# A 256-step recurrence with its weights as two scaled fp16 parts, and two set-up chains in other places

### What is the reference?

```python
def _L2_ffn_ref(x, U_i, V_i, b_i, U_f, V_f, b_f, U_c, V_c, b_c, U_o, V_o, b_o):
    ...
    def step(carry, xs):
        h, c = carry
        xi_t, xf_t, xg_t, xo_t = xs
        i_t = jax.nn.sigmoid(xi_t + h @ V_i)
        f_t = jax.nn.sigmoid(xf_t + h @ V_f)
        g_t = jnp.tanh(xg_t + h @ V_c)
        o_t = jax.nn.sigmoid(xo_t + h @ V_o)
        c_new = h * c + i_t * g_t
        h_new = o_t * jnp.tanh(c_new)
        return ((h_new, c_new), h_new)
    (_, _), hs = lax.scan(step, (h0, c0), (xi, xf, xg, xo))
...
    t = t + _L2_attn_ref(_ln_t(t), ...)
    t = t + _L2_ffn_ref(_ln_t(t), ...)
    t = t + _L3_attn_ref(_ln_t(t), ...)
    t = t + _L3_ffn_ref(_ln_t(t), ...)
```

### What was edited?

The recurrent weights are divided by a power of two taken from their largest value, multiplied by 4096 and split in two fp16 parts; h1 meets both in six matmuls, h2 the first in three. The input weights and the bias are scaled alike, and the two tanh of a step undo it with a scale that ScalarE holds in a register. The largest value is found in slice attention: VectorE reduces the weights, and two DMAs (column to DRAM, then spread to all partitions) bring it to every partition. The third normalisation makes the scale on VectorE and all set-up of the recurrence on Pool. The expert scale's reduction and two like DMAs go to the fourth normalisation, and the rest of its chain to the head of sigmoid attention.

```diff
--- before.py
+++ after.py
...
@@ -43,6 +43,8 @@
 E = 16
 HID = 128
 XSCALE = 2.0 ** 10
+VSCALE = 2.0 ** 12
+HSCALE = 2.0 ** 12
 
 
...
@@ -1230,6 +1233,19 @@
                 dve.wait_ge(s["centred"], t + 1)
                 dve.tensor_copy(dev[:, t // GT, t % GT, :], bank[CENTRE[t % 2]][:]).then_inc(s["copied"], 1)
 
+            def recurrent_scale():
+                r = m.rscale
+                dve.tensor_reduce(r[:, 0:1], m.vall[:], AXX, ALU.max).then_inc(s["top_step"], 1)
+                dve.wait_ge(s["top_step"], 1)
+                dve.tensor_scalar(r[:, 0:1], r[:, 0:1], 2.0 ** -20, None, ALU.max).then_inc(s["top_step"], 1)
+                dve.wait_ge(s["top_step"], 2)
+                bits = r[:, 0:1].bitcast(mybir.dt.int32)
+                dve.tensor_scalar(bits, bits, 0x7F800000, None, ALU.bitwise_and).then_inc(s["top_step"], 1)
+                dve.wait_ge(s["top_step"], 3)
+                dve.reciprocal(r[:, 1:2], r[:, 0:1]).then_inc(s["top_step"], 1)
+                dve.tensor_scalar(r[:, 2:3], r[:, 0:1], 1.0 / (VSCALE * HSCALE), None, ALU.mult)\
+                   .then_inc(s["top_step"], 1)
+
             def invert(i):
                 dve.wait_ge(s["std_ready"], i + 1)
                 dve.reciprocal(inv[:, i, :], std[:, i, :]).then_inc(s["inv_ready"], 1)
@@ -1241,6 +1257,10 @@
                     dve.tensor_tensor(out_view(i, q), bank[SPREAD[i][q]].rearrange("p (k n) -> p k n", k=GT),
                                       dev[:, i, :, q * P:(q + 1) * P], ALU.mult).then_inc(s["xn_ready"], 1)
 
+            if prefix == "ln3":
+                recurrent_scale()
+            if prefix == "ln4":
+                dve.tensor_reduce(m.etop[:], m.wtop[:], AXX, ALU.max).then_inc(s["top_step"], 1)
             for t in range(GT + 2):
                 copy(t)
             invert(0)
@@ -1250,6 +1270,44 @@
             invert(1)
             scale(0, range(2, 4))
             scale(1, range(4))
+
+        if prefix == "ln3":
+            @block.gpsimd
+            def _(pool):
+                pool.memset(m.terms[:], 0.0).then_inc(s["cleared"], 1)
+                pool.memset(m.cells[:], 0.0).then_inc(s["cleared"], 1)
+                pool.memset(m.h_unscale[:], 1.0 / HSCALE).then_inc(s["cleared"], 1)
+                pool.memset(m.h1[:], 0.0).then_inc(s["cleared"], 1)
+                pool.memset(m.h2[:], 0.0).then_inc(s["cleared"], 1)
+                pool.memset(m.xn_steps[:, COLS:], 0.0).then_inc(s["cleared"], 1)
+                pool.wait_ge(s["cleared"], 1)
+                pool.memset(m.factors.rearrange("p (b k) -> p b k", k=3)[:, :, 1], 1.0).then_inc(s["cleared"], 1)
+                pool.memset(m.addends.rearrange("p (b k) -> p b k", k=3)[:, :, 0], 1.0).then_inc(s["cleared"], 1)
+                pool.wait_ge(s["top_step"], 5)
+                for g, n in enumerate("gio"):
+                    half = 1.0 if n == "g" else 0.5
+                    pool.tensor_scalar(m.vs[:, g, :], p[f"v_{n}"], m.rscale[:, 1:2], half * VSCALE, ALU.mult, ALU.mult)\
+                        .then_inc(s["scaled"], 1)
+                    pool.tensor_scalar(m.u[:, g, :], p[f"u_{n}"], m.rscale[:, 1:2], half * VSCALE * HSCALE,
+                                       ALU.mult, ALU.mult).then_inc(s["halves"], 1)
+                pool.tensor_scalar(m.ls_bias[0:3, :], p["lstm_b"][0:3, :], p["lstm_half"][0:3, :], VSCALE * HSCALE,
+                                   ALU.mult, ALU.mult).then_inc(s["halves"], 1)
+                pool.wait_ge(s["halves"], 4)
+                pool.tensor_scalar(m.ls_bias[0:3, :], m.ls_bias[0:3, :], m.rscale[0:3, 1:2], None, ALU.mult)\
+                    .then_inc(s["halves"], 1)
+                pool.wait_ge(s["scaled"], 3)
+                pool.tensor_copy(m.vh[:], m.vs[:]).then_inc(s["scaled"], 1)
+                pool.wait_ge(s["scaled"], 4)
+                pool.tensor_tensor(m.vl[:], m.vs[:], m.vh[:], ALU.subtract).then_inc(s["scaled"], 1)
+
+        if prefix == "ln4":
+            @block.sync
+            def _(sp):
+                sp.wait_ge(s["top_step"], 1)
+                sp.dma_start(m.vrow.rearrange("o p -> p o"), m.etop[:]).then_inc(s["top_stored"], 16)
+                sp.wait_ge(s["top_stored"], 16)
+                sp.dma_start(m.vall[:], m.vrow.broadcast_to([P, P])).then_inc(s["top_landed"], 16)
+                sp.wait_ge(s["top_landed"], 16)
 
 
...
@@ -1447,6 +1505,7 @@
                 dve.sem_inc(s[n], start)
             dve.tensor_scalar(b_slice[:], p["b_slice"], LOG_NEG_LOG_EPS, None, ALU.subtract).then_inc(s["bs_ready"], 1)
             dve.memset(temp[:], 0.0).then_inc(s["bs_ready"], 1)
+            dve.tensor_reduce(m.vtop[:], m.recurrent, AXX, ALU.max, apply_absolute_value=True).then_inc(s["v_top"], 1)
             dve.wait_ge(s["bs_ready"], 2)
 
             def step(t, k, ahead, first, second, third):
@@ -1551,6 +1610,14 @@
 
             run(dve, step)
 
+        @block.sync
+        def _(sp):
+            sp.wait_ge(s["v_top"], 1)
+            sp.dma_start(m.vrow.rearrange("o p -> p o"), m.vtop[:]).then_inc(s["v_stored"], 16)
+            sp.wait_ge(s["v_stored"], 16)
+            sp.dma_start(m.vall[:], m.vrow.broadcast_to([P, P])).then_inc(s["v_landed"], 16)
+            sp.wait_ge(s["v_landed"], 16)
+
         @block.gpsimd
         def _(pool):
...
@@ -1569,33 +1636,24 @@
     p = m.par
     STEPS = 8
     CH = STEPS * HB
-    SC = 2.0 ** 12
+    SC = HSCALE
     with ExitStack() as c:
         def sb(name, shape, dt=F32):
             return c.enter_context(nc.sbuf_tensor(f"ls_{name}", shape, dt))
 
         xn = m.xn_steps
         hs = sb("hs", [P, 2 * STEPS, HB])
-        hx, unscale = sb("hx", [P, 2, STEPS, HB]), sb("unscale", [P, STEPS, HB])
-        u = sb("u", [P, 3, P])
-        bias = sb("bias", [P, P])
-        vs, rest = sb("vs", [P, 3, P]), sb("rest", [P, 3, P])
-        vp = [sb(f"v{k}", [P, 3, P], BF16) for k in range(3)]
...
@@ -1623,8 +1681,6 @@
                 else:
                     pe.matmul(bank[2 + b][:, 0:CH], u[:, 2, :], x, start=False, stop=False, skip_group_check=True)
 
-            pe.wait_ge(s["u_ready"], 1)
-            pe.wait_ge(s["zeros"], 1)
             for part in range(5):
                 prepare(0, 0, part)
             with pe.Fori(0, HW // (2 * STEPS)) as i:
@@ -1633,36 +1689,33 @@
                         t = 2 * STEPS * i + STEPS * b + q
                         pe.wait_ge(s["h1_ready"], t + 1)
                         ig, o = o_of(b, q)
-                        for part in range(3):
+                        for v in (vh, vl):
                             for g in range(3):
-                                pe.matmul(ig[:, g, :] if g < 2 else o, vp[part][:, g, :], h1[:],
+                                pe.matmul(ig[:, g, :] if g < 2 else o, v[:, g, :], h1[:],
                                           start=False, stop=False, skip_group_check=True)
                         pe.wait_ge(s["h2_ready"], t + 1)
                         for g in range(3):
-                            for part in range(2):
-                                mm = pe.matmul(ig[:, g, :] if g < 2 else o, vp[part][:, g, :], h2[:],
-                                               start=False, stop=(part == 1), skip_group_check=True)
+                            mm = pe.matmul(ig[:, g, :] if g < 2 else o, vh[:, g, :], h2[:],
+                                           start=False, stop=True, skip_group_check=True)
                             if g:
                                 mm.then_inc(s["z_done"] if g == 1 else s["zo_done"], 1)
                         if q < 5:
                             prepare(2 * i + b + 1, 1 - b, q)
-            pe.wait_ge(s["scale_step"], 2)
-            pe.transpose(bank[6][0:1, 0:P], top[:, 0:1], p["ident"]).then_inc(s["turned"], 1)
-            pe.wait_ge(s["scale_step"], 4)
-            pe.matmul(bank[7][:, 0:1], ones[:], top[0:1, 2:3], start=True, stop=True).then_inc(s["spread"], 1)
 
         @block.scalar
         def _(act):
             act.activation(tc[:, 0:1], p["ident"][:, 0:1], ACT.Tanh).then_inc(s["warm"], 1)
+            back = act.alloc_register("ls_back")
+            act.reg_load(back, m.rscale[0:1, 2:3].bitcast(mybir.dt.int32))
             with act.Fori(0, HW // (2 * STEPS)) as i:
                 for b in range(2):
                     for q in range(STEPS):
                         t = 2 * STEPS * i + STEPS * b + q
                         act.wait_ge(s["z_done"], t + 1)
                         act.activation(two_gates, bank[b][:, 2 * q * HB:2 * (q + 1) * HB].rearrange(
-                            "p (g b) -> p g b", g=2), ACT.Tanh).then_inc(s["gates_ready"], 1)
+                            "p (g b) -> p g b", g=2), ACT.Tanh, scale=back).then_inc(s["gates_ready"], 1)
                         act.wait_ge(s["zo_done"], t + 1)
-                        act.activation(to[:], bank[2 + b][:, q * HB:(q + 1) * HB], ACT.Tanh)\
```

(109 more changed lines are left out.)

### Where does the old version spend its time?

One profiled execution on the slowest core, in us unless ns is written; L12 is line 12 of the kernel. 1 busy time (PEld: TensorE's weight loads), 2 busy tenths in 40 slices (PEclk: granted clock), 3 DMA queues, 4 the chain that ended last, 5 costly groups with the idle time before them and its releaser, 6 DMA issues. The chain is left out here.

```text
span 1314.1 us, 27039 instructions
## 1 busy us (share of the span) xinstructions
PE 1012.1 (77%) x9646; PEld 581.0 (44%) x9646; DVE 846.2 (64%) x2450; ACT 514.9 (39%) x1332; POOL 274.8 (21%) x376
## 2 busy tenths in 40 slices
PE   6877868677998566666666666667973999999996
PEld 2366643343677354544445454543531333333332
DVE  7697638644656655555555555554356888888885
ACT  3544524352544223222322232223542545545442
POOL 4504112100000000000000000000100455556556
PEclk9889988777999855555555555557985999999998
DMA  7000002000000000000000000000002755555550
GB/s 234 1 1 1 1 2 81 0 1 0 1 0 1 1 1 0 0 0 0 0 0 0 0 0 0 0 0 1 0 1 70 157 119 136 114 128 133 113 133 9
DMA packets 10675, 47.39 MB, mean 36 GB/s; under 512 B 1520, under 2 KB 5744, under 8 KB 6128
## 3 DMA queue, kind: packets, MB, share of 16 engines
q1 hardware_dynamic: 10608, 46.49, 14.5%
HBM read 43.86 MB, written 2.62 MB: 35 GB/s over the span
## 5 line engine op out<-in xcount | busy, mean ns | idle before, releaser
L1638 PE MATMUL wide<-ls_h,ls_v 128*128 128x16 f16 x2304 | 104.6, 176 | 145.4 <-DVE ls_h L1737 142.0
L2147 ACT ACTIVATE ex_gated<-wide,unscale 128x1024 f32<-128x1024 f32 x128 | 142.3, 1114 | 140.2 <-PE wide L2113 139.6
L2163 DVE TENSOR_TENSOR ex_hid<-wide,ex_gated 128x1024 f32<-128x1024 f32 x128 | 155.9, 1223 | 40.0 <-ACT ex_gated L2147 28.0
L1638 PEld LDWEIGHTS wide<-ls_h,ls_v 128*128 128x128 bf16 x2304 | 81.5, 105 | 214.4 <-DVE ls_h L1737 214.3
L2089 POOL TENSOR_TENSOR ex_acc<-ex_part,ex_acc 128x512 f32<-128x512 f32 x120 | 152.5, 1271 | 95.0 <-DVE ex_part L2179 80.8
L1727 DVE TENSOR_TENSOR_SCAN ls_cells<-ls_terms 128x48 f32<-128x48 f32 x256 | 73.9, 289 | 124.1 <-ACT ls_terms L1662 124.1
L1662 ACT ACTIVATE ls_terms<-wide 128x32 f32<-128x32 f32 x256 | 54.4, 213 | 229.1 <-PE wide L1643 229.1
L2125 PE MATMUL wide<-ex_hid,w 128*64 128x512 f32 x512 | 116.7, 598 | 0.0
L2113 PE MATMUL wide<-xh,wh 64*128 64x512 f16 x512 | 99.2, 384 | 5.5 <-PEq L81 3.7
L2113 PE MATMUL wide<-xh,wl 64*128 64x512 f16 x512 | 98.3, 380 | 0.0
L2113 PE MATMUL wide<-xl,wh 64*128 64x512 f16 x512 | 98.3, 380 | 0.0
(11 more groups left out here) (368 smaller groups left out, 1863.9 us busy)
## 6 DMA issues: line engine op xcount, KB each, us to landing
ex_d<-route SPq DMA_DIRECT2D x64, 512.0 KB, 6.3
par_attn<-in_attn SPq DMA_DIRECT2D x1, 2704.0 KB, 13.2
par_rest<-in_rest SPq DMA_DIRECT2D x1, 2523.5 KB, 18.6
L_xin<-in_x SPq DMA_DIRECT2D x8, 256.0 KB, 5.7
w<-in_w SPq DMA_DIRECT2D x1, 2048.0 KB, 8.1
out<-ex_acc SPq DMA_DIRECT2D x16, 128.0 KB, 3.5
w<-in_w SPq DMA_DIRECT2D x1, 512.0 KB, 9.1
route<-ro_dt SPq DMA_DIRECT2D x2, 256.0 KB, 2.0
```

The source lines that it names most:

```text
L1638: pe.matmul(ig[:, g, :] if g < 2 else o, vp[part][:, g, :], h1[:], start=False, stop=False, skip_group_check=True)
L2147: act.activation(gated[:, n % 2, :], pair_of_up(n // GS, 2 * (n % GS))[:], ACT.Silu, scale=m.unscale[:, 0:1]).then_inc(s["gated_ready"], 1)
L2163: dve.tensor_tensor(hid[:, n % (2 * GS), :], pair_of_up(n // GS, 2 * (n % GS) + 1)[:], gated[:, n % 2, :], ALU.mult).then_inc(s["hid_ready ...
```

### How long did it take before?

| what | before |
|---|---|
| time, median of 3 runs (lowest to highest) | 1316.96 us (1315.24 to 1318.18) |
| span of the profiled execution | 1314.1 us |
| busy: PE, PEld, DVE, ACT, POOL | 1012.1, 581.0, 846.2, 514.9, 274.8 us |
| DVE's first set-up operation of the recurrence stage | at 453.32 us |
| PE's first matmul of the recurrence stage | at 457.36 us |
| last matmul group of the recurrence | at 885.28 us |
| first matmul of the normalisation behind it | at 890.64 us |
| granted PE clock in 600 to 800 us | 0.50 |

### Did it help?

Change in run time: -1.6%.

The changed kernel took 1295.92 us (median; 1292.46 to 1297.58), the kernel before 1316.7 us in the same comparison: a ratio of 0.9841 with a 95% interval of 0.9821 to 0.9862, some 21 us faster. The profiled execution's span went from 1314.1 to 1294.0 us.

The account below looks back on a forecast made before the run. The prediction took the serial 256-step ring of TensorE, ScalarE, VectorE, TensorE as the bound, no engine being full. It summed 1317.0 - 15.4 - 3.9 - 1.9 + 0.6 = 1296.4 us and predicted 1297, 8 in 10 between 1288 and 1309.

Parts of the forecast that it names:

- Taking three h1 matmuls away gives nothing: In each recurrence step: the last of nine h1 matmuls issues by about 605.70, when VectorE's h2 ends, so no gain.
- 0.06 us a step over all 256 steps, 15.4 us: Recurrence loop: tanh waits behind two h2 matmuls instead of four, saving two spacings, 0.06 us a step.
- Set-up off the path, 3.9 us at the head and 1.9 at the end: Recurrence stage: set-up hides on Pool in the normalisation before, saving 3.9 us; without the end's scale chain 1.9 us go.
- 0.6 us for the new small chains, the DMAs and Pool beside VectorE: Allowance of 0.6 us added for new VectorE chains, two pairs of DMAs and Pool slowing VectorE.
- the strongest way to slower: Recurrence step's two tanh: register scale delaying the first 0.1 us costs 26 us, about 1322 us; slower overall had 0.07.

### Why was the prediction right, and where a term was off?

**The main cause.** Each step of the recurrence is a ring over three engines. Fifteen matmuls became nine, but only two of the six taken out lay on the ring: between the arrival of h2 and the tanh stood four matmuls, and now stand two. That stretch went from 0.31 to 0.26 us, a usual step from 1.633 to 1.578 us, the loop (first tanh to last) from 424.09 to 411.69 us, 12.4 of the 20.1 us of span. The set-up taken out of the stage's head and end gave another 6.2 us. With both weight parts against h2 put back alone the loop took 424.05 us and the kernel 1310.22 us. With three more matmuls over h1 alone, nine again, the loop took 412.15 us and the kernel 1297.41 us. With nine matmuls in the kernel before, its set-up unchanged, the loop took 412.07 us and the kernel 1304.43 us.

**Taking three h1 matmuls away gives nothing.** The prediction said so from a tie: the ninth is issued by about 0.23 us after the first, and h2 is written just then. It held: the h2 matmuls start 0.29 us after the first in either kernel. They start 0.06 us after h2 is written, and h1's start 0.06 us after h1, so it is h2's arrival that they wait for.

**0.06 us a step over all 256 steps, 15.4 us.** This term was too large; the loop gave 12.4. Two spacings of 0.029 us had been rounded up to 0.06, and the median spacing is 0.027; a usual step gave 0.055 us, which is 1.1 us less over 224 steps. And the 31 steps at the head of each later group of eight gave next to nothing, where the sum had taken 1.9 us for them. They were 1.880 us long and are 1.877: Pool unscales and adds eight steps' output there, VectorE's scan ends 0.11 us after Pool's addition in both kernels, and a tanh that comes sooner only makes the scan wait. The prediction took its spacing from a usual step and multiplied by the number of steps. With Pool's two operations left out these steps took 1.65 us in the kernel before and 1.58 in the changed one, and the loops of the two lay 14.4 us apart. The Trainium skill, SBUF — State Buffer, section "Summary: rules for kernel authors", states that when a VectorE instruction has two inputs in SBUF while a Pool instruction reads SBUF, the second one to issue fully blocks until the first finishes. The trace agrees in that Pool was first and the scan, 0.50 or 0.56 us long, always ended after it. A scan takes 0.26 us alone, and the 0.11 us don't tell how much of it ran beside Pool.

**Set-up off the path, 3.9 us at the head and 1.9 at the end.** This held; in the traces it is 4.2 and 1.9: TensorE's first matmul of the stage comes 0.03 us after the table load where it came 4.1 us after, and the next stage opens 3.06 us after the last tanh where it was 5.00.

**0.6 us for the new small chains, the DMAs and Pool beside VectorE.** This was too much: slice attention and the third normalisation together grew by 0.07 us. In the third normalisation VectorE's five small operations end at 434.6 us, before its first copy of a TensorE result at 434.82, which waited for TensorE; Pool's set-up ends at 439.9, with the stage open until 453.

**The tanh's scale from a register**, the strongest way to slower, costs nothing: 0.26 us from the first h2 matmul to the tanh with a constant as with a register, and 0.21 us for the tanh.

**Not in the sum.** Some 1.8 us came from stages behind the recurrence, 1.2 of them from the fourth normalisation and sigmoid attention; the stages ahead of slice attention took back 0.2. The fourth normalisation begins at the lower clock level in both, 1.2 GHz (granted clock 0.50), which the whole loop had. Windows of one microsecond in the kernel before, then in the changed one, from 3.4 and 1.7 us into the stage:

```profile
894.00:895.00 1.00, 1.00 (x2) 0.34 (x1) 0.57 (x1) 0.14 (x1) 0.00 (x0) 0.50 0.00 0
895.00:896.00 1.00, 1.00 (x3) 0.48 (x2) 0.17 (x2) 0.63 (x1) 0.00 (x0) 0.70 0.00 0
896.00:897.00 1.00, 1.00 (x10) 0.16 (x8) 0.83 (x2) 0.33 (x1) 0.00 (x0) 1.00 0.00 0
```

```profile
874.00:875.00 1.00, 1.00 (x2) 0.33 (x1) 0.60 (x1) 0.00 (x0) 0.00 (x0) 0.50 0.00 0
875.00:876.00 1.00, 1.00 (x3) 0.42 (x2) 0.32 (x2) 0.63 (x1) 0.00 (x0) 0.87 0.00 0
876.00:877.00 1.00, 1.00 (x3) 0.30 (x2) 0.83 (x2) 0.50 (x1) 0.00 (x0) 1.00 0.00 0
```

(Behind each window stand its length and the busy time of TensorE; the column before the last two is the granted clock.) The clock rises about 5 us into the stage before and 3 us into it after. That isn't the change's doing as far as the runs show: with three more h1 matmuls, and everything else as in the changed kernel, the stage took 20.98 us, longer than the 20.53 before. Over the seven traces the clock rose 2.9 to 5.8 us into the stage, which took 19.75 us with the earliest rise and 20.98 with the latest. With the set-up as before it took 19.97, 20.53 and 20.96 us, with the set-up of the changed kernel 19.75, 19.75, 20.17 and 20.98, so the two can't be told apart. What sets the moment of the rise stays open.

So 1296.4 us against 1295.92 is closer than its terms, and that part is luck. The sum took 3.0 us too much for the loop; 1.6 us from stages that it did not speak of and 0.9 us by which it was too careful on the set-up and the small chains made up for most of it.

### What carries over to other kernels?

In a loop that is a ring over engines, count the matmuls behind the last operand that arrives; those ahead of it are free as long as they are issued before it arrives. Before a saving per step is multiplied by the number of steps, list the lengths of all steps: a few of them can end on something else, here on another engine's work once in eight steps, and they keep their length. Constants and reductions for which a stage waits at its head and end are worth their full length, here 4.2 and 1.9 us, when they move to a place where their engine would wait anyway.

### What did the runs show of the hardware?

- VectorE's scan with two inputs in SBUF (0.26 us alone) ended 0.11 to 0.12 us after the end of a Pool addition that it overlapped, in all 31 such steps of either kernel, whether it began some 0.05 us after Pool (changed kernel) or 0.10 (kernel before). A small VectorE operation of two inputs, 0.18 us alone, took 0.44 us beside Pool's multiplication.
- At a granted clock of 0.50 (1.2 GHz), 128x128 weights in bf16 or fp16 against 16 columns follow each other about every 0.03 us, while one takes 0.174 us from start to end. Six in a row thus took 0.33 us, and a matmul more or less behind the last operand is worth 0.03 us.
- ScalarE's tanh took 0.21 us with its scale a constant or from a register.
